# Two fused transformer blocks: constants, a zeroing and a negation leave VectorE, attention sums of layer 1 written channel-outermost, normalisings and turned pairs chosen singly

## The diff under test

- Turned pairs are named singly: six instead of eight. Layer 0 keeps the first pair of chunks 0, 2 and 3, layer 1 that of chunks 1, 2 and 3. A chunk with another mixture reads other mixed columns of the query and key weights; two more such mixtures per layer stand at the end of the weights (one DMA with the rest).
- The constants move from VectorE to GpSimd, one zeroing of `v_own` to ScalarE, and GpSimd subtracts the mean itself, so that VectorE no longer negates it.
- GpSimd takes seven normalisings, chosen singly, instead of the eight of the second half of each block; VectorE takes nine instead of eight.
- In layer 1 the product with v is written channel-outermost, so that its normalisation reads and writes adjacent elements.
- All places are new, and 8 idle products instead of 11 stand between the steps of TensorE.

```diff
-TURNED = ((0,), (0,))
+TURNED = (
+    (0, 0, 0), (0, 2, 0), (0, 3, 0), (1, 1, 0), (1, 2, 0), (1, 3, 0),
+)
 ON_POOL = (
-    (0, 0, 1), (0, 1, 1), (0, 2, 1), (0, 3, 1), (1, 0, 1), (1, 1, 1), (1, 2, 1), (1, 3, 1),
+    (0, 0, 0), (0, 0, 1), (0, 3, 0), (1, 0, 1), (1, 1, 1), (1, 2, 0), (1, 2, 1),
 )
...
 WARM = {
-    ('masked', 0, 0, 0): 5, ('turn_hat', 0, 2, 0): 2, ('turn_gate', 1, 2, 0): 4,
+    ('turn_hat', 0, 1, 0): 4, ('proj', 0, 1, 0): 4,
 }
...
+def keys_of(kind, layer, chunk):
+
+    return tuple(int(kind == "masked") ^ ((layer, chunk, pair) in TURNED) for pair in range(PAIRS))
...
+            pool.memset(b_ada1[:], 0.0).then_inc(ones_ready, 1)
+            pool.wait_ge(ones_ready, 1)
+            pool.memset(b_ada1[:, :, SCALE::3], 1.0).then_inc(ones_ready, 1)
             pool.wait_ge(exponent_ready, 1)
+
+            def constants(_, __, ___):
+
+                pool.wait_ge(vec_in, 16)
+                pool.wait_ge(ones_ready, 2)
+                pool.tensor_tensor(b_ada1[:].rearrange("p l n -> p (l n)"), b_ada1[:].rearrange("p l n -> p (l n)"),
+                                   vec[:, BIAS0:BIAS0 + 12], ALU.add).then_inc(consts_ready, 1)
...
-                pool.wait_ge(neg_ready, nth("neg", layer, c, part))
                 pool.wait_ge(rstd_ready, nth("rstd", layer, c, part))
                 for t in range(CT):
-                    last = pool.tensor_scalar(x_hat[:, c, t], x_tok[:, CT * c + t], mean_neg[:, c, t:t + 1],
-                                              rstd[:, c, t:t + 1], ALU.add, ALU.mult)
+                    last = pool.tensor_scalar(x_hat[:, c, t], x_tok[:, CT * c + t], mean_var[:, c, t, 0:1],
+                                              rstd[:, c, t:t + 1], ALU.subtract, ALU.mult)
...
+            act.activation(v_own[:, CHUNKS - 1].rearrange("p b t h w -> p (b t h w)").rearrange("p (n f) -> p n f", f=P),
+                           idle[:].unsqueeze(1).broadcast_to([P, SEQ_PER_TILE * CT * HEADS * VW // P, P]),
+                           ACT.Identity).then_inc(v_zeroed, 1)
...
-            def zero(_, __, ___):
-                dve.memset(v_own[:, CHUNKS - 1], 0.0).then_inc(v_zeroed, 1)
...
-            def negative(layer, c, part):
-                dve.wait_ge(aggr_done, CT * nth("aggr", layer, c, part))
-                dve.tensor_scalar(mean_neg[:, c], mean_var[:, c, :, 0], -1.0, None, ALU.mult).then_inc(neg_ready, 1)
...
-                dst = att[:, c].rearrange("p (w n) -> p n w" if layer else "p (n w) -> p n w", w=CH)
-                dve.tensor_tensor(dst, pv_columns(layer, c)[:, :, 0:CH],
-                                  sum_inv[:, c].unsqueeze(2).broadcast_to([P, CT * HEADS, CH]),
-                                  ALU.mult).then_inc(dve_taken, 1)
+                if layer:
+                    dve.tensor_tensor(att[:, c].rearrange("p (w n) -> p w n", w=CH), pv_columns(layer, c)[:, 0:CH, :],
+                                      sum_inv[:, c].unsqueeze(1).broadcast_to([P, CH, CT * HEADS]),
+                                      ALU.mult).then_inc(dve_taken, 1)
...
+                    n = WINDOWS[layer].index(keys_of(kind, layer, c))
+                    if n > 1:
+                        pe.wait_ge(w_rest_in[layer], 16)
+                    at = W_QK + P * n if n < 2 else W_MORE[layer] + P * (n - 2)
...
-                    "p (t b h w) -> p t b h w", t=CT, b=SEQ_PER_TILE, w=VW)
...
+                    "p (w t b h) -> p t b h w" if layer else "p (t b h w) -> p t b h w", t=CT, b=SEQ_PER_TILE, w=VW)
```

More of the change, by code:

```diff
@@ L47 @@
 B_ADA = (BIAS0, BIAS0 + 6)
[L48 to L56, removed]
+B_FF1 = (BIAS0 + 12, BIAS0 + 16)
+B_QK = BIAS0 + 18
+ROW_BV0 = BIAS0 + 22
+B_O = (ROW_BV0 + HEADS, ROW_BV0 + HEADS + 1)
+B_FF2 = (ROW_BV0 + HEADS + 2, ROW_BV0 + HEADS + 3)
+VEC_COLS = ROW_BV0 + HEADS + 4
+W_ADA, W_QK, W_V = 0, 6 * P, 8 * P
@@ L57 @@
 W_O, W_FF1 = 9 * P, 10 * P
 W_FF2 = tuple(W_FF1 + f * P for f in FF)
-W_COLS = tuple(W_FF2[n] + FF[n] * P for n in range(2))
+W_MORE = tuple(W_FF2[n] + FF[n] * P for n in range(2))
 SHIFT, SCALE, GATE = 0, 1, 2
+HALF = P // 2
 PLACES = (
     {
[L69 to L115, removed]
-    },
-    {
[L118 to L158, removed]
@@ new lines @@
+        "silu": {0: (4.37,)},
+        "consts": {0: (3.9,)},
+        "cond": {0: (5.2,), 1: (5.65,)},
+        "ada": {0: (5.86,), 1: (6.58,)},
+        "stat": {0: (3.72, 5.3, 6.2, 7.79), 1: (22.22, 29.57, 33.05, 35.24)},
+        "aggr": {0: (4.23, 6.04, 7.64, 9.26), 1: (23.47, 30.26, 33.56, 36.14)},
+        "rstd": {0: (4.58, 6.38, 7.99, 9.6), 1: (23.81, 30.6, 33.9, 36.48)},
+        "hat_pool": {0: (5.32, None, None, 10.96), 1: (24.55,)},
+        "turn_hat": {0: (6.34, 7.81, 9.42, 12.36), 1: (25.76, 32.15, 36.42, 39.18)},
@@ new lines @@
+        "mod": {0: (6.79, 8.26, 9.87, 13.62), 1: (26.52, 32.71, 36.98, 39.96)},
+        "shift": {0: (7.3, 8.78, 10.38, 14.13), 1: (27.04, 33.23, 37.5, 40.48)},
+        "masked": {0: (8.49, 10.37, 11.91, 18.41)},
+        "mask": {0: (9.14, 11.23, 12.68, 19.76)},
+        "plain": {0: (8.04, 9.65, 15.27, 20.72)},
+        "copy": {0: (8.69, 10.89, 15.92, 21.37)},
+        "v": {0: (8.94, 12.59, 17.97, 17.53)},
+        "copy_v": {0: (10.59, 15.3, 18.6, 18.16)},
+        "move_v": {0: (11.01, 15.72, 21.08, 18.58)},
@@ new lines @@
+        "scores": {0: (10.91, 14.66, 16.93, 23.15), 1: (11.31, 16.52, 19.44, 23.55)},
+        "max": {0: (11.64, 15.42, 19.05, 23.96), 1: (12.28, 17.5, 21.62, 25.54)},
+        "diag": {0: (12.46, None, 19.86, 25.43)},
+        "shifted": {0: (13.69, None, 21.26, 26.88)},
+        "exp_turned": {0: (14.8, None, 22.37, 28.18)},
+        "sub": {0: (None, 16.15), 1: (13.01, 18.44, 22.6, 26.86)},
+        "exp": {0: (None, 16.89), 1: (14.13, 19.18, 23.34, 27.6)},
+        "turn": {0: (None, 20.67), 1: (14.81, 20.06, 24.93, 28.28)},
@@ new lines @@
+        "pv": {0: (15.8, 22.24, 26.16, 29.14)},
+        "inv": {0: (16.76, 23.21, 27.47, 30)},
+        "norm": {0: (17.15, 23.61, 27.91, 30.4)},
+        "fold": {0: (18.1, 24.59, 29.23, 31.13)},
+        "proj": {0: (18.86, 25.31, 29.85, 31.65)},
+        "gate": {0: (19.68, 26.14, 30.75, 32.33), 1: (34.4, 38.97, 44.59, 50.18)},
+        "turn_gate": {0: (20.49, 28.34, 31.41, 34.16), 1: (36.19, 40.54, 45.48, 51.07)},
+        "res": {0: (21.28, 28.89, 31.99, 34.78), 1: (36.64, 41.1, 45.93, 51.52)},
@@ new lines @@
+        "ff1": {0: (30.51, 34.84, 40.77, 41.67),
+                1: (28.57, 35.29, 39.41, 45.71),
+                2: (27.89, 34.39, 39.86, 44.58),
+                3: (30.96, 35.74, 38.73, 41.22)},
+        "gelu": {0: (31.17, 35.49, 41.42, 42.33),
+                 1: (30.35, 35.94, 40.06, 46.37),
+                 2: (29.96, 35.04, 40.52, 45.23),
+                 3: (31.62, 36.39, 39.38, 41.88)},
+        "ff2": {0: (32.38, 36.95, 42.57, 48.17)},
+        "hat": {0: (None, 7.12, 8.73), 1: (None, 31.47, 35.62, 37.32)},
+    },
@@ new lines @@
+    {
+        "cond": {0: (13.03,), 1: (20.04,)},
+        "ada": {0: (13.96,), 1: (27.73,)},
+        "stat": {0: (37.84, 41.56, 46.39, 53.16), 1: (61.87, 67.9, 70.89, 73.5)},
+        "aggr": {0: (38.35, 42.07, 46.9, 54.15), 1: (63.23, 68.61, 72.06, 74.01)},
+        "rstd": {0: (38.69, 42.41, 47.24, 54.49), 1: (63.58, 68.95, 72.4, 74.35)},
+        "hat": {0: (39.44, 43.16, None, 55.65), 1: (None, None, None, 75.1)},
+        "turn_hat": {0: (40.31, 44.35, 49.95, 56.53), 1: (66.53, 70.72, 74.17, 75.78)},
+        "mod": {0: (40.76, 44.97, 50.56, 57.12), 1: (67.14, 71.27, 74.61, 76.23)},
+        "shift": {0: (41.28, 45.49, 51.08, 57.63), 1: (67.66, 71.79, 75.13, 76.75)},
+        "masked": {0: (42.12, 46.19, 52.95, 58.44)},
+        "mask": {0: (42.77, 46.84, 53.6, 59.09)},
+        "plain": {0: (45.03, 50.18, 52.49, 60.99)},
+        "copy": {0: (45.69, 50.83, 53.15, 61.99)},
+        "v": {0: (47.73, 50.63, 53.4, 61.45)},
+        "copy_v": {0: (48.66, 51.83, 55.42, 62.41)},
+        "move_v": {0: (49.08, 52.25, 55.84, 62.83)},
+        "scores": {0: (47.13, 51.49, 55.72, 62.65), 1: (46.73, 51.9, 57.1, 63.05)},
+        "max": {0: (48.8, 52.53, 57.45, 63.39), 1: (47.46, 53.55, 58.81, 64.02)},
+        "sub": {0: (49.53,), 1: (48.19, 54.28, 60.49, 64.88)},
+        "exp": {0: (51.25,), 1: (50.24, 55.72, 61.41, 65.62)},
+        "turn": {0: (51.92,), 1: (50.91, 56.51, 62.24, 66.53)},
+        "pv": {0: (53.92, 57.7, 63.65, 67.49)},
+        "inv": {0: (54.9, 58.55, 64.62, 68.35)},
+        "norm": {0: (55.28, 59.41, 65.49, 68.75)},
+        "fold": {0: (56.16, 60.16, 66.19, 69.49)},
+        "turn_rows": {0: (56.76, 60.74, 66.75, 70.01)},
+        "rows": {0: (58.09, 61.45, 67.48, 70.47)},
+        "proj": {0: (58.88, 62, 68.2, 71.02)},
+        "gate": {0: (59.77, 62.85, 69.11, 71.68), 1: (72.66, 75.62, 79.47, 80.36)},
+        "turn_gate": {0: (60.52, 64.36, 69.68, 72.42), 1: (73.55, 76.46, 80.13, 80.94)},
+        "res": {0: (61.1, 65.85, 70.13, 73.04), 1: (74.15, 76.91, 80.74, 81.38)},
```

(175 more changed lines are left out.)

2 lines of the change are left out of this document (removed).

## What the kernel has to compute

```python
def block(x, c):                       # layer 0; layer 1 has biases on q, k, v and an exact gelu
    shift1, scale1, gate1, shift2, scale2, gate2 = split(silu(c) @ w_ada + b_ada, 6)
    h = layernorm(x) * (1 + scale1) + shift1
    k, q, v = heads(h @ w_qkv)
    p = softmax(q @ k.T * score_scale)                   # 32 x 32 for each head and sequence
    x = x + gate1 * ((p @ v) @ w_proj + b_proj)          # layer 1 mixes tokens and heads before w_proj
    h = layernorm(x) * (1 + scale2) + shift2
    return x + gate2 * (gelu(h @ w1 + b1) @ w2 + b2)     # hidden 512 in layer 0, 256 in layer 1
```

## Baseline

| what | value |
|---|---|
| time, median of 3 (range) | 88.77 us (88.77 to 89.97) |
| the profiled execution: its time, its span | 89.69 us, 87.9 us |
| TensorE busy | 80.9 us, 92% |
| VectorE busy | 69.2 us, 79% |
| ScalarE busy | 44.5 us, 51% |
| GpSimd busy | 38.6 us, 44% |
| chain that ended last, TensorE's share | 80% |
| chain that ended last, VectorE's share | 6% |

### One profiled run, no edit

How to read it: one execution, slowest core, us unless ns; L and a number is a source line. 1 busy time by engine, 2 the same in 40 slices (tenths; PEclk the granted TensorE clock), 3 DMA queues, 4 the chain that set the end, 5 groups by cost and what they waited for, 6 DMA issues and landing times.

```text
span 87.9 us, 3550 instructions
## 1 busy us (share of the span) xinstructions
PE 80.9 (92%) x1462; PEld 61.6 (70%) x1462; DVE 69.2 (79%) x215; ACT 44.5 (51%) x94; POOL 38.6 (44%) x65
## 2 busy tenths in 40 slices
PE   5979799999989999999999999999999598999960
PEld 5958586785859578887887975786865284686730
DVE  5399987696998999769845978799999889767160
ACT  4300818974670594162594889396940470431600
POOL 7337456140466272439740451812409118687000
PEclk9999999999999999999999999999999999999997
DMA  1999611021211000000000020110111000000303
GB/s 23 348 309 310 250 34 40 12 58 34 58 24 34 17 7 0 0 0 7 0 4 0 0 57 18 30 45 17 45 50 41 0 7 4 0 0 7 109 11 119
DMA packets 3712, 4.68 MB, mean 53 GB/s; under 512 B 752, under 2 KB 3184, under 8 KB 3696
## 3 DMA queue, kind: packets, MB, share of 16 engines
q1 hardware_dynamic: 3552, 4.33, 15.7%
q10 hardware_dynamic: 144, 0.12, 0.4%
HBM read 2.74 MB, written 0.52 MB: 37 GB/s over the span
## 4 chain that ended last, share of the span: by engine, by line
PE 80%; DVE 6%; DMA 3%; issue 3%; POOL 3%; ACT 2%; DVEq 0%; POOLq 0%
PE work L793 13%; PE work L801 12%; PE slot L723 10%; PE slot L743 9%; PE work L696 9%; PE work L679 9%; PE work L761 6%; PE work L782 5%; PE work L706 4%; DMA x_tok<-x_dram 3%; PE work L673 3%; ACT masked_T L451 2%; DVE x_tok L629 1%; POOL x_hat L414 1%; DVE stats L533 1%
## 5 line engine op out<-in xcount | busy, mean ns | idle before, releaser
L484 ACT ACTIVATE hidden<-work,vec 128x256 f32<-128x256 f32 x24 | 10.8, 473 | 15.3 <-PE work L793 15.3
L407 POOL TENSOR_TENSOR rstd<-mean_var,half_neg 128x2 f32<-128x2 f32 x16 | 11.1, 699 | 14.0 <-DVE mean_var L538 13.7
L430 POOL TENSOR_TENSOR x_mod<-x_mod,ada 128x256 f32<-128x256 f32 x16 | 9.9, 616 | 14.0 <-DVE x_mod L555 14.0
L422 POOL TENSOR_TENSOR diag<-vec,row_max 128x512 f32<-128x512 f32 x8 | 8.4, 1049 | 12.8 <-DVE row_max L564 12.8
L793 PE MATMUL work<-x_mod,w 128*128 128x256 f32 x48 | 13.5, 393 | 0.1
L621 DVE SCALAR_TENSOR_TENSOR gated<-work,vec,ada 128x256 f32<-128x256 f32 x16 | 7.6, 478 | 5.0 <-PE work L801 4.4
L801 PE MATMUL work<-hidden,w 128*128 128x256 f32 x48 | 11.5, 380 | 0.0
L723 PE MATMUL slot<-masked_T,plain_T 32*32 32x128 f32 x512 | 10.7, 274 | 0.3 <-ACT probs_T L469 0.3
L451 ACT ACTIVATE masked_T<-work,vec 128x256 f32<-128x256 f32 x16 | 6.3, 489 | 8.9 <-PE work L696 8.9
L793 PEld LDWEIGHTS work<-x_mod,w 128*128 128x128 f32 x48 | 8.2, 189 | 2.2 <-issue 0.8
L743 PE MATMUL slot<-diag,one_quad 32*32 32x256 f32 x128 | 8.9, 381 | 0.9 <-issue 0.9
(11 more groups left out here) (60 smaller groups left out, 137.0 us busy)
## 6 DMA issues: line engine op xcount, KB each, us to landing
v_own<-v_tok SPq DMA_DIRECT2D x32, 36.0 KB, 2.3
w<-weights_dram SPq DMA_DIRECT2D x2, 384.0 KB, 5.1
w<-weights_dram SPq DMA_DIRECT2D x1, 576.0 KB, 6.0
x_tok<-x_dram SPq DMA_DIRECT2D x4, 128.0 KB, 3.4
out_dram<-x_tok SPq DMA_DIRECT2D x4, 128.0 KB, 2.1
w<-weights_dram SPq DMA_DIRECT2D x2, 192.0 KB, 5.1
w<-weights_dram SPq DMA_DIRECT2D x1, 320.0 KB, 6.8
vec<-vectors_dram ACTq DMA_DIRECT2D x1, 118.0 KB, 3.1
```

The source lines that it names most:

```text
L407: pool.tensor_tensor(rstd[:, c], mean_var[:, c, :, 1], half_neg[:], ALU.pow).then_inc(rstd_ready, 1)
L422: pool.tensor_tensor(diag[:, c, pair].rearrange("p (n q) -> p n q", q=SEQ), eye.unsqueeze(1).broadcast_to([P, PAIR * CT * HPG, SEQ]), row_ ...
L430: pool.tensor_tensor(by_seq(x_mod[:, c]), by_seq(x_mod[:, c]), ada_of(layer, 3 * part + SHIFT, c), ALU.add).then_inc(mod_ready, 1)
L484: act.activation(hidden[:, c, f], bank_of("ff1", layer, c, f)[:, 0:CW], GELU[layer], bias=column(B_FF1[layer] + f)).then_inc(act_taken, 1)
```

## A guess before measuring

TensorE was taken to bound the kernel almost from end to end. Its chain loses 2.0 us in the middle and 0.3 at start and end, waits return 0.7: 88.8 - 1.6 = 87.2 us, between 85.9 and 88.7.

## On the chip

New time over old: 1.033, so slower.

The changed kernel is slower: 92.47 us (median of 4, 91.82 to 94.62) against 89.25 us for the kernel before on the same chip (median of 4, 88.77 to 89.97), a ratio of 1.033 between the runs that compare (medians 92.15 and 89.25), 95% interval 1.020 to 1.046. The profiled execution took 91.82 us, with a span of 90.0 us. Some executions are some 2 us longer than the others of the same kernel (here the one of 94.62 us), so ratios, comparisons and counts of comparable runs leave them out, and from the four traces of such an execution (GpSimd adding, the old kernel with the subtraction, the first swap, the changed kernel once more), where the first 12 matrix products take 2.74 to 2.77 us instead of 1.52, only lengths of single operations and waits behind the start are read.

A forecast was written before the change was run, and what follows sets the result against it.

The forecast's parts named there:

- TensorE is the bound and loses about 2.0 us in two pairs and up to 0.6 in idle products: TensorE, busy 80.9 of 87.9 us: two fewer maximum-by-matmul pairs save about 2.0 us, three fewer idle products at most 0.6.
- The negation is a gain of 1.24 us on VectorE: VectorE's normalisings: it loses eight negations of the mean, 155 ns each, 1.24 us in all.
- VectorE's total stays: VectorE: two pairs add 2.63 us, one normalising some 0.8; negations, layer 1's normalisations by sums, zeroing and constants offset them.
- The start gains a little: Start of TensorE's chain: 0.3 us less was claimed for the start and the end; zeroing and constants leave VectorE before 10 us.
- The strongest way to the other side is strided writes of the product with v, and VectorE between 50 and 70 us: 256 strided matmul writes and VectorE stalls eat over 2 us: 89.5 us; no own chance, slower by over 2% had 0.08.
- New waits on VectorE give back perhaps 0.7 us: TensorE's chain: waits on VectorE's longer way (subtract, exponential, transposition) cost perhaps 0.7 us of the gain.

The follow-up runs named there:

- the first swap: The changed kernel with layer 0's copies of v for chunk 2 issued before those for chunk 3, nothing else moved; its one comparable run took 90.55 us.

## Review

### Why the prediction was wrong

The main cause is GpSimd's normalising. The change turned its operation from (x + (-mean)) * rstd into (x - mean) * rstd, so that VectorE need not negate the mean, and on GpSimd the tile of 128 x 128 then takes 799 ns instead of 447. A normalising is two tiles, 0.70 us longer. With that operation alone set back to an addition (and layer 0's copies of v for chunk 2 issued ahead of those for chunk 3, in both kernels) the time was 88.95 us instead of 91.79: 2.8 us. The kernel before took 89.8 us beside them, so this one word turns a gain of 0.9 us into a loss of 2.0. The same one word put into the kernel before made its one comparable run 92.89 us, against 89.16 to 89.96.

In the changed kernel four of the seven normalisings on GpSimd stand on the chain that ended last, at 5.25, 69.46, 74.10 and 78.26 us, each with 1.57 to 1.59 us, and 4 x 0.70 is 2.8 us. That this meets the measured 2.8 to a tenth is partly luck. In the reordered kernel with the subtraction only three stand on the chain, 2.1 us, and with the addition two are left, 0.89 us each, with VectorE's work in the place of others.

Point by point:

- *TensorE is the bound and loses about 2.0 us in two pairs and up to 0.6 in idle products.* Right as work, near enough: it is busy 78.5 us instead of 80.9 (by groups, which overlap, the maximum's matmuls 2.5 us less and the idle products 0.8 less, where at most 0.6 was expected). But the span follows only if TensorE is kept fed, and its idle time rose from 7.0 to 11.5 us. The chain of the kernel before was also read too smoothly: between 8.4 and 70.6 us, where the prediction saw no real gap, it leaves TensorE for ScalarE at 9.13 us (1.57 us) and at 25.17 us (0.60 us), and 0.88 us at 68.27 us have no named cause.
- *The negation is a gain of 1.24 us on VectorE.* This is the step that failed. The negations did leave, but the same line of the change gives GpSimd another operation, and the sum has no term for GpSimd, so its side stood at nothing without a reason. It cost 0.70 us a normalising and 2.8 us of the time. GpSimd was busy for only 44% of the span before, but its normalising stands between the statistics and TensorE's transposes, and TensorE waited 3.1 us for it in four places, where the kernel before has 0.2 us.
- *VectorE's total stays.* Right: 69.2 to 69.7 us, with the operations that were priced within 13 ns of their length before, and layer 1's normalisation by the sums down to 418 ns.
- *The start gains a little.* Wrong: the first chunk's normalising, moved to GpSimd, ran from 5.25 to 6.83 us, and TensorE waited 0.4 us for it and 0.5 us for the next chunk's on VectorE. The first product behind the modulation started at 9.04 us instead of 8.39; with GpSimd adding (and the copies reordered) it started at 8.51, still no gain.
- *The strongest way to the other side is strided writes of the product with v, and VectorE between 50 and 70 us.* It named the way in which the change did come out, slower, but neither reason held: a matmul of that product took 199 ns on average in both kernels, and VectorE was busy 9.36 us of the ten from 60 to 70 us, less than the 9.86 before. From 50 to 60 us it was busier, 9.17 us instead of 8.60, but over both stretches TensorE lost only 0.13 us of busy time (18.98 instead of 19.11).
- *New waits on VectorE give back perhaps 0.7 us.* Probably too little, and in another place. Even with GpSimd adding and the copies of v reordered, TensorE waited 1.7 us in four places for normalisings on VectorE, where the kernel before shows no such wait. That kernel's 88.95 us is 0.9 us under the mean of 89.8 for the kernel before, not the 1.6 that was forecast. With GpSimd adding and the order of the change as it was, the one comparable run took 90.16 us, 0.6 above the kernel before (89.55).

What the runs leave open: putting the negation back on VectorE, with GpSimd adding and the copies of v as in the change, brought the time only to 91.0 us. Two of the negations stand on its chain, 0.17 us each, so they explain at most a small part. Both kernels that add without the reordered copies (90.16 and 91.0 us) stay above the one that adds with them (88.95). In the trace of the first, TensorE waits 2.1 us in three places for copies of v, against 0.8 us in one place in the changed kernel. That points to the copies, but it is not shown, since on the subtracting kernel the same reordering saved nothing clear of the scatter.

### What to carry to other kernels

A rewrite that saves one engine an operation is to be priced on the engine that takes it over, by a row of that very operation on that engine, also when only one operand or one word changes. An engine with half its time free can still be the one that the tail waits for, so look at where its operations stand between two others before calling them free. And when an operation grows, multiply the growth by the times it stands on the chain that ended last for a first estimate: here 4 x 0.70 us gave 2.8, beside a measured 2.4 to 2.8. It is no more than an estimate, because the chain takes another way once the operation is short again.
